# Expert rows sorted without gaps, masked passes over pairs of tile and expert, and earlier offsets and first queries, in a four-layer gated cross-attention and mixture-of-experts kernel

## The diff under test

Sorting: rows of all experts now follow each other without gaps, in 16, 32 and 32 tiles. A tile can hold rows of several experts, so the loop runs over 23, 39 and 39 passes, each a pair of tile and expert; `tile_at`, `slot_at` and `expert_of` say which. A pass computes the whole tile with its expert, and VectorE adds the result to the tile's output under a mask of rows (`in_pass`). Outputs of all tiles have their own place, cleared to zero first; transposed tiles stay in a ring of 16. A tile is scattered after pass `q + 7`; up to 21 gathers are issued ahead of the first scatter. The loops of TensorE, VectorE and ScalarE are written out in place of `Fori`. The zero rows in DRAM are gone.

```diff
-TQ = {l: TOPK[l] * NT + E - 1 for l in TOPK}
+ST = {l: TOPK[l] * NT for l in TOPK}
+TQ = {l: ST[l] + E - 1 for l in TOPK}
+RING = 16
+AHEAD = 20
+def loads_at(l, p):
+    have = lambda n: min(ST[l], 1 + n + (min(n, 8) // 2))
+    return range(have(p), have(p + 1))
 ...
                 def scatter_tile(q):          # GpSimd
-                    g.wait_ge(sem("y_taken"), QB[l] + q + 3)
-                    g.indirect_dma_start(rows_y, ..., yq[:, q % YS, :], None)
+                    g.wait_ge(sem("y_taken"), QB[l] + q + E + 2)
+                    g.indirect_dma_start(rows_y, ..., yq[:, q, :], None)
-                for q in range(XS):
-                    gather_tile(q)
-                for q in range(TQ[l]):
-                    if q + XS < TQ[l]:
-                        gather_tile(q + XS)
+                gathered = 0
+                for q in range(ST[l]):
+                    while gathered < min(ST[l], q + AHEAD + 1):
+                        gather_tile(gathered)
+                        gathered += 1
                     scatter_tile(q)
 ...
+                def clear(lo):                # VectorE
+                    own(v.memset(yq[:, lo:lo + 4, :], 0.0))
+                def take_output(p):
+                    at = v.value_load(tile_at[0:1, p:p + 1], min_val=0, max_val=ST[l] - 1)
+                    v.wait_ge(sem("y_mm"), QB[l] + p + 1)
+                    v.wait_ge(sem("y_taken"), QB[l] + p + 2)
+                    src = ps[:, 4 + p % 2, 0:P]
+                    if l != 2:
+                        own(v.tensor_tensor(sg[:, p % 2, 0:P], src, wst[:, p % 4, F:F + D], ALU.add))
+                        own.wait()
+                        src = sg[:, p % 2, 0:P]
+                    y = yq[:, bass.ds(at, 1), :]
+                    v.scalar_tensor_tensor(y, src.unsqueeze(1), in_pass[:, p:p + 1], y, ALU.mult, ALU.add
+                                           ).then_inc(sem("y_taken"), 1)
+                def one_pass(p):
+                    if p + 2 < np_:
+                        stage(p + 2)
                     if l == 2:
 ...
+                    if p % 4 == 0 and p + 4 < ST[l]:
+                        clear(p + 4)
+                        own.wait()
+                    if p > 0:
+                        take_output(p - 1)
+                stage(0)
+                pass_tiles()
+                stage(1)
+                clear(0)
+                pass_rows()
+                own.wait()
+                for p in range(np_):
+                    one_pass(p)
+                take_output(np_ - 1)
 ...
+                def hidden(p):                # TensorE
+                    pe.wait_ge(sem("w_staged"), QB[l] + p + 1)
+                    if p == 0:
+                        at = 0
+                    else:
+                        at = pe.value_load(slot_at[0:1, p:p + 1], min_val=0, max_val=min(p, RING - 1))
+                    xt = xqT[:, bass.ds(at, 1), :].rearrange("p o n -> p (o n)")
+                    pe.wait_ge(sem("xqT_ready"), SB[l] + min(p, ST[l] - 1) + 1)
```

```diff
             def attention(l):                # VectorE
                 if l > 1:
                     v.wait_ge(sem("offset_mm"), l - 1)
                     own(v.tensor_scalar(offset[:, :], ps[:, 4, 0:P], gates[:, l:l + 1], None, ALU.mult), "offset_ready")
+                    add_offset()
                 keys(0)
 ...
+                if l == 1:                    # VectorE, behind the expert loop
+                    v.tensor_copy(bvs[:, :], bv2[:, 0:1].to_broadcast([P, P])).then_inc(sem("bvs_ready"), 1)
+                    v.tensor_scalar(masked_bk[:, :], ...).then_inc(sem("bvs_ready"), 1)
                 for n in range(4):
+                    if n == 3:
+                        v.sem_inc(sem("tail_open"), 1)
 ...
+                queries(0)                    # ScalarE
                 fetch_table(ACT.Exp)
-                queries(0)
 ...
                         if first:             # TensorE, group 0 of layers 1 and 2
-                            dense(3, 36)
+                            dense(3, 30)
 ...
+                pe.wait_ge(sem("tail_open"), l)
                 if l > 1:
                     ...
-                queries_keys(0)
+                dense(3, 20)
+                def entry(c):
+                    if l != 3 and c == 1:
+                        queries_keys(0)
+                norm_T(entry)
+                if l == 3:
+                    queries_keys(0)
 ...
             for l in (1, 2, 3):
-                norm_T()
                 attention(l)
```

More of the change, by code:

```diff
@@ L42 @@
 TOPK = {1: 1, 2: 2, 3: 2}
-TQ = {l: TOPK[l] * NT + E - 1 for l in TOPK}
+ST = {l: TOPK[l] * NT for l in TOPK}
+TQ = {l: ST[l] + E - 1 for l in TOPK}
 NQ = {l: -(-TQ[l] // 4) * 4 for l in TOPK}
+SB = {l: sum(ST[m] for m in TOPK if m < l) for l in TOPK}
 QB = {l: sum(TQ[m] for m in TOPK if m < l) for l in TOPK}
@@ L56 @@
 NQM = max(NQ.values())
-SECOND = T + NQM * P
+SECOND = T
 XS = 8
[L59 to L65, removed]
+RING = 16
[3 more added lines that the diff above has]
+    return range(have(p), have(p + 1))
 UNITS = 4
@@ L228, in flamingo_kernel @@
         source = sb("source", [P, NQM])
-        unused = sb("unused", [P, NQM])
         row_in = sb("row_in", [P, NQM], U32)
         row_out = sb("row_out", [P, NQM], U32)
-        reached = sb("reached", [1, max(NQ.values()), E])
-        expert_f = sb("expert_f", [1, max(NQ.values())])
+        opens = sb("opens", [P, E])
+        experts_open = sb("experts_open", [P, max(TQ.values())])
+        tile_before = sb("tile_before", [P, max(TQ.values())])
+        bounds = sb("bounds", [P, 2, max(TQ.values())])
+        in_pass = sb("in_pass", [P, max(TQ.values())])
+        tile_at = sb("tile_at", [1, max(NQ.values())], I32)
+        slot_at = sb("slot_at", [1, max(NQ.values())], I32)
         expert_of = sb("expert_of", [1, max(NQ.values())], I32)
@@ L253, in flamingo_kernel @@
         sg = view(1024, 1024).rearrange("p (u t) -> p u t", u=2)
[L254 to L257, removed]
+        xq = view(6144, XS * D).rearrange("p (s d) -> p s d", s=XS)
+        xqT = view(7168, RING * P).rearrange("p (u t) -> p u t", u=RING)
+        wst = view(2048, 4 * 2 * F).rearrange("p (s n) -> p s n", s=4)
+        yq = view(9216, max(ST.values()) * D).rearrange("p (s d) -> p s d", d=D)
+        reached = view(13312, max(TQ.values()) * E).rearrange("p (q e) -> p q e", e=E)
+        bounded = view(13696, max(TQ.values()) * E).rearrange("p (q e) -> p q e", e=E)
         place_hot = view(8960, 2 * NT * P // 2).bitcast(F16).rearrange("p (k j r) -> p k j r", k=2, j=NT)
@@ L352, in _ @@
                 sp.dma_start(rows_x[0:T, :].rearrange("(j p) d -> p j d", p=P), xh[:, :, :]).then_inc(sem("x_stored"), 16)
-                for s_ in range(YS):
-                    sp.wait_ge(sem(f"y_scattered{s_}"), 16 * slot_uses(l + 1, YS, s_))
+                sp.wait_ge(sem("y_scattered"), 16 * (SB[l] + ST[l]))
                 for n in range(4):
@@ L480, in _ @@
             own(g.tensor_scalar(token[:, 1, :], token_i[:, :], -1.0, None, ALU.mult))
-            own(g.tensor_copy(spare[:, :], spare_i[:, :]))
+            own(g.tensor_copy(row_mark[:, :], row_mark_i[:, :]))
             own.wait()
@@ L1000, in group @@
                         scores(i, 1)
-                        if first and l == 2:
-                            add_offset()
                         if older:
@@ L1014, in group @@
                     scores(i, 1)
-                    if first:
-                        add_offset()
-                    else:
+                    if not first:
                         outputs(i - 1, 1)
@@ L1121, in experts @@
                 v.wait_ge(sem("places_mm"), l)
[L1122 to L1126, removed]
+                own(v.tensor_copy(tiles_a[:, E:], ps[:, 5, 0:E]))
                 for k, (dst, src) in enumerate(((tiles_b, tiles_a), (tiles_a, tiles_b), (tiles_b, tiles_a))):
@@ L1132, in experts @@
                 first = tiles_b[:, E - 1:2 * E - 1]
-                own(v.tensor_scalar(firstrow[:, :], first, float(P), None, ALU.mult))
-                own.wait()
                 own(v.tensor_tensor(tmpe[:, :, :], ps[:, 6, 0:NT * E].rearrange("p (j e) -> p j e", e=E),
-                                    firstrow[:, :].unsqueeze(1).to_broadcast([P, NT, E]), ALU.add))
-                nk, nq = TOPK[l], NQ[l]
+                                    first.unsqueeze(1).to_broadcast([P, NT, E]), ALU.add))
+                nk, nq, np_ = TOPK[l], ST[l], TQ[l]
                 own.wait()
@@ L1168, in experts @@
                                         ).then_inc(sem("places_hot"), 1)
-                own(v.tensor_tensor(reached[:, 0:nq, :], tile_f[:, 0:nq].unsqueeze(2).to_broadcast([1, nq, E]),
-                                    tiles_b[0:1, E - 1:2 * E - 1].unsqueeze(1).to_broadcast([1, nq, E]), ALU.is_ge))
+                own(v.tensor_scalar(opens[:, :], first, 1.0 / P, -63.5 / P, ALU.mult, ALU.add))
                 own.wait()
```

(131 more changed lines are left out.)

48 lines of the change are left out of this document (21 added, 27 removed).

## The computation

```python
def _L1_ffn_ref(...):            # one expert per token
    routes = argmax(softmax(t @ switch_w + switch_b))
    for e in range(8):
        y = gelu(t @ w1[e] + b1[e]) @ w2[e] + b2[e]
        out = where(routes == e, y, out)
    return out * route_prob_max
def _L2_ffn_ref(...):            # two per token, comb from a softmax of the top 2
    for e in range(8):
        out = out + comb[:, e] * ((silu(t @ g[e].T) * (t @ u[e].T)) @ d[e].T)
    return h + out
def _L3_ffn_ref(...):            # two per token
    for e in range(8):
        out = out + combine[:, e] * (relu(xf @ w1[e] + b1[e]) @ w2[e] + b2[e])
# for every layer l:
x = x + tanh(g_xattn[l]) * xattn_l(layernorm(x), ctx)
x = x + tanh(g_ffn[l]) * ffn_l(layernorm(x))
```

## Where the time went without the edit

| | |
|---|---|
| time, median of 3 (lowest, highest) | 1109.13 us (1108.78, 1119.62) |
| the profiled execution's own time / its span | 1103.28 us / 1101.4 us |
| mean granted TensorE clock | 0.85 of full speed |
| busy: PE / DVE / ACT / POOL | 769.8 / 692.1 / 458.2 / 284.5 us |

### Its profile

One profiled execution on the slowest core, in us unless ns is written; L12 is line 12 of the kernel. 1 busy time (PEld: TensorE's weight loads), 2 busy tenths in 40 slices (PEclk: granted clock), 3 DMA queues, 4 the chain that ended last, 5 costly groups with the idle time before them and its releaser, 6 DMA issues.

```text
span 1101.4 us, 22975 instructions
## 1 busy us (share of the span) xinstructions
PE 769.8 (70%) x8190; PEld 641.2 (58%) x8191; DVE 692.1 (63%) x1705; ACT 458.2 (42%) x990; POOL 284.5 (26%) x328
## 2 busy tenths in 40 slices
PE   0437438026997593799969799946999997649880
PEld 0326133024776593577758799944777776649770
DVE  5866977885575534677766555656677767453334
ACT  1462627542344362365525333313343444226550
POOL 1000000000000474165540577620000000037771
PEclk9759759556999697699987799978999999759995
DMA  7400000003201014500001111144000000101114
GB/s 192 126 1 1 1 0 1 0 0 120 55 0 40 27 54 130 170 1 1 1 1 40 37 49 47 42 151 113 2 0 0 0 0 2 40 24 52 50 53 125
DMA packets 72966, 48.07 MB, mean 44 GB/s; under 512 B 19546, under 2 KB 65636, under 8 KB 72900
## 3 DMA queue, kind: packets, MB, share of 16 engines
q1 hardware_dynamic: 64484, 31.80, 10.7%
q0 software_dynamic: 6464, 13.25, 3.8%
q10 hardware_dynamic: 1952, 2.15, 0.6%
HBM read 33.74 MB, written 13.43 MB: 43 GB/s over the span
## 4 chain that ended last, share of the span: by engine, by line
PE 49%; DVE 25%; POOL 8%; issue 6%; ACT 6%; DMA 5%; ACTq 0%; DVEq 0%; POOLq 0%; SPq 0%
PE ps L2175 8%; PE ps L2189 5%; PE ps L2019 4%; PE ps L1663 4%; POOL rows_y L557 3%; PE ps L1959 3%; POOL arena L552 3%; DMA rows_y<-arena,row_out 2%; PE ps L1972 2%; PE ps L1915 2%; PE ps L1932 2%; PE ps L1675 2%; DVE x L1251 2%; DVE bst L581 2%; PE ps L1896 2%
## 5 line engine op out<-in xcount | busy, mean ns | idle before, releaser
L2175 PE MATMUL ps<-arena 128*128 128x128 f32 x1120 | 148.8, 283 | 0.7 <-ACT arena L1601 0.3
L552 POOL DMA_INDIRECT arena<-rows_x,row_in x101 | 100.2, 992 | 183.0 <-DVEq L1232 153.2
L2175 PEld LDWEIGHTS ps<-arena 128*128 128x128 f32 x1120 | 138.3, 198 | 2.2 <-issue 0.7
L2189 PE MATMUL ps<-arena 128*128 x808 | 110.9, 281 | 7.9 <-DVE arena L1200 7.7
L557 POOL DMA_INDIRECT rows_y<-arena,row_out x101 | 104.8, 1037 | 42.5 <-issue 19.6
L1663 PE MATMUL ps<-q,onesb 128*128 128x256 bf16 x523 | 79.2, 290 | 47.8 <-DVEq L889 47.8
L2189 PEld LDWEIGHTS ps<-arena 128*128 128x128 f32 x808 | 99.2, 193 | 13.6 <-issue 13.3
L1186 DVE COPY arena<-arena 128x644 f32 (+1 forms) x101 | 61.5, 609 | 64.0 <-DVE arena L1200 30.5
L1466 ACT COPY arena<-ps 128x512 f32<-128x512 f32 (+1 forms) x96 | 46.4, 515 | 109.5 <-PE ps L1959 109.5
L918 DVE TENSOR_REDUCE arena<-ps 128x8 f32<-128x512 f32 (+1 forms) x96 | 57.3, 597 | 53.9 <-PE ps L1932 35.0
L1612 ACT ACTIVATE arena<-ps,arena 128x128 f32<-128x128 f32 x248 | 70.9, 368 | 44.5 <-PE ps L2175 44.5
(11 more groups left out here) (302 smaller groups left out, 1620.8 us busy)
## 6 DMA issues: line engine op xcount, KB each, us to landing
arena<-rows_y SPq DMA_DIRECT2D x20, 256.0 KB, 4.3
arena<-in_L_ffn_w SPq DMA_DIRECT2D x2, 2048.0 KB, 9.3
arena<-in_L_ffn_w SPq DMA_DIRECT2D x16, 256.0 KB, 6.6
rows_x<-xh SPq DMA_DIRECT2D x3, 1024.0 KB, 5.0
rows_x<-zero SPq DMA_DIRECT2D x1, 2560.0 KB, 10.9
arena<-in_L_ffn_gate_proj SPq DMA_DIRECT2D x8, 256.0 KB, 4.6
arena<-in_L_ffn_up_proj SPq DMA_DIRECT2D x8, 256.0 KB, 4.7
arena<-in_L_ffn_down_proj SPq DMA_DIRECT2D x1, 2048.0 KB, 9.7
```

What stands on the lines that cost most here:

```text
L552: g.indirect_dma_start(xq[:, q % XS, :], None, rows_x, bass.IndirectOffsetOnAxis(row_in[:, q:q + 1], 0)).then_inc(sem(f"xq_loaded{q % XS}" ...
L2175: ins = pe.matmul(ps[:, 2 * m + s_ % 2, P * f:P * f + P], wst[:, s_ % 4, lo:lo + P], xqT[:, s_ % 2, :], start=True, stop=True)
L2189: ins = pe.matmul(ps[:, 4 + s_ % 2, 0:P], hT[:, s_ % 2, f, :], w2[:, P * f:P * f + P], start=(f == 0), stop=(f == NF - 1))
```

## Forecast, written ahead of the run

The prediction took GpSimd to bound the expert loops of layers 1 and 3 and TensorE that of layer 2. Loops at -4 us and attention starts at -13 us gave -17 us: 1092 us, range 1073 to 1108.

## On the chip

Change in run time: -0.85%.

The changed kernel takes 1098.88 us (median of 20 runs), the kernel before 1108.35 us (20 runs): ratio 0.9915, 95% interval 0.9892 to 0.9938, so 9.5 us faster. The forecast was 1092 us. The two profiled executions differ by less, 1095.6 against 1101.4 us of span: the profiled execution of before was one of its faster ones (1103.28 us against a median of 1108.35).

What follows compares the result with a forecast made beforehand.

Steps and rivals of the forecast that it cites:

- GpSimd bounded the loops of layers 1 and 3, and TensorE that of layer 2: Expert loops: GpSimd's transfers make 2.56 us a tile in layers 1 and 3; TensorE 2.8 us a tile in layer 2.
- VectorE's second register load: Expert loops: a second load in each pass makes a pass cost 2.1 to 2.4 us; three loops together -4 us.
- The forecast's sum: The three expert loops together: -4 us.
- Layer 1's loop: Layer 1's expert loop: a change of -2 to +2 us.
- The starts of the attentions: Attention starts: earlier offsets, keys amid transposes, warmed TensorE, 30 unread matmuls save about 5, 6 and 2 us: -13 us.
- the forecast gain: Start of layer 3's attention: about 2 us saved.
- the case given the highest chance: Whole kernel: faster by over 1%, chance 0.64.
- the gain forecast for layer 2's start: Start of layer 2's attention: about 6 us saved.

Runs made afterwards that it cites:

- the sorting alone: The changed kernel with its second part undone: offsets, unread matmuls, queries and keys at the attention starts as before; 1101.95 us, ratio 0.9918.
- the starts alone: The kernel before with only the second part: earlier offsets, 20 unread matmuls, queries and keys within transposes, 30 unread in group 0; 1101.25 us, ratio 0.9886.

## Looking back

### Why the forecast's direction and range held, and where its terms were off

The main cause of the small gain: taking 21 of 101 pairs of indirect transfers off GpSimd freed the expert loops of layers 1 and 3, but each pass got a second number to load into a register on VectorE and one on TensorE, and these two engines then stood at 2.0 us (some 3.1 us in the ten of 62 passes that also clear output tiles to zero) and 2.2 us a pass. With both numbers replaced by constants the kernel took 1073.24 us, ratio 0.964 to the kernel before, where the change has 0.9915, and these two loops fell from 63.2 and 98.2 to 54.6 and 86.4 us.

- *GpSimd bounded the loops of layers 1 and 3, and TensorE that of layer 2.* Right. After the change GpSimd's scatters wait 83 us for VectorE, and layer 2's loop moved by 0.2 us (118.5 to 118.3) although it lost seven pairs as well. The Trainium skill, "DMA: Bandwidth & Descriptors", section "Anatomy of one DMA — SWDGE (gpsimd) path", puts a fixed cost of about 2.0 us on one such transfer, mostly completion and not setup; the rows agree in kind, as a gather lands a median 2.5 us after its issue while GpSimd is held for only about 1.3 us.
- *The number of expert passes stays, and VectorE's second register load eats most of what GpSimd gives back: 2.1 to 2.4 us a pass, three loops together -4 us.* Right in kind and nearly in size: 2.0 us for a plain pass, 3.1 for one with a clear, 2.14 and 2.20 us on the mean of layers 1 and 3, and -1.9 us (281.5 to 279.6) in the traces; -3.1 us with the sorting alone. By layer it was +2.5, -0.2 and -4.2 us against a forecast of -2 to +2, 0 to +6, and up to -10: layers 1 and 2 lie just outside, on opposite sides, so that the sum came this near is in part luck. What was missed is TensorE. It also got a second load, and it alone holds a pass at 2.21 us: with only VectorE's number fixed the loops gained nothing. The forecast's sum was near, but it named one of two engines, and with only TensorE's number fixed the two loops gained 5.3 us.
- *Layer 1's loop.* It got 2.5 us longer although a pass took the same, 2.14 against 2.12 us. The start accounts for it: the third pass began 12.6 us behind the first gather, in place of 9.4 us. TensorE now transposes two tiles ahead of pass 1 where it had transposed one, and waited 1.4 us for their gathers. This is read from the traces and was not tried by itself.
- *The starts of the attentions save 5, 6 and 2 us, -13 us.* This term is the step that failed. The traces give -4.9, -2.3 and +2.7 us, and with the starts alone -4.3, +0.9 and +1.8 us. Layer 1 was right. In layer 2 no gain is shown: five kernels have these starts unaltered (the changed one, the starts alone, and the three with one or both numbers fixed), and this stage took 166.5 to 170.8 us in them, against 168.8 us before. The first scores came 2.9 us earlier there, but TensorE idled 3.27 us ahead of them, as ScalarE finished the transposed tiles before it took queries and keys; the warmed clock was lost (granted 1.00 up to 450 us, 0.50 from 451 us on), and the 30 unread matmuls took 5.82 us where 36 had taken 5.61. In layer 3 the forecast gain came, as the attention got 1.5 us shorter (1.5 to 2.9 in the five kernels). Then TensorE's clock fell to its lower level during the routing behind it, a cost that the sum put at nothing: from the normalisation to the end of the logits 12.4 in place of 7.5 us.
- *On the clock.* While layer 3's logits are computed the granted clock is 1.00 before and 0.50 after, 2.4 and 1.2 GHz. The Trainium skill, "TensorE: Matmul & The Clock Gate", section "What's actually happening", says that the gate has just these two levels and drops to the lower one when the array idles. The 3.27 us of idle in layer 2 agree, and filling them with 24 unread matmuls brought the next 30 from 5.82 to 3.45 us. In layer 3's routing TensorE idled 2.0 us in both kernels and then worked again, and within 2 us of that the clock fell in one and held in the other; there the measurement decides, and why it fell is open.
- *Filling that idle time would bring the rest.* Tried, and it did not: with TensorE kept busy the kernel took 1102.35 us (0.9898), as layer 1's stage lost 6.5 us, 5 of them in its routing, where the clock now fell too. Layer 2's attention got no shorter (119.0 against 116.4 us).
- *Sum and chances.* -17 us was forecast and -9.5 us measured, inside the range of 1073 to 1108 us; but the case given the highest chance, faster by over 1%, missed by a little (0.85%). Some 4 us of the 9.5 stay unplaced, as the two profiled executions differ by only 5.8 us. That the direction came out rests on layer 1's start and layer 3's loop; the gain forecast for layer 2's start was not there.

### What to carry to other kernels

When a change takes work from the engine that bounds a loop, list for every other engine what a pass newly holds, and count register loads on each of them: here they are half a microsecond or less each, show as idle time or "issue" and not as busy time, and two engines reached the new limit together, so that curing one alone gave 0 or 5 us and both 20. Work that only warms TensorE has to be read as far as the next clock fall, not just to the place where it stands: layer 3's attention got 1.5 us shorter, and 200 us behind its start the routing took 5 us more at the lower clock.

### What the runs showed of the hardware

- In the expert loops a number loaded into a register by VectorE leaves a gap of 0.48 to 0.56 us behind a short instruction and 0.23 us behind a 0.50 us copy; an output address from a register adds another 0.11 us (0.15 against 0.04 us) ahead of the accumulate.
- On TensorE one such load a pass was hidden (1.90 us a pass); with two a pass took 2.21 us.
- In layer 3's routing the granted clock fell after TensorE had taken up work again: idle for 2.00 us up to 944.20 us, then 5.00 of 5.00 us busy in both windows from 945 us on, with 0.56 and then 0.50. The same sixteen matmuls took 3.42 us in all six kernels with the new starts, and 1.90 us in both others, where the same idle time of 2.00 us left the clock at 1.00.
